# Causal attention scores of two heads at once on two 64-row tiles of TensorE, inside a two-layer MoE kernel

## What was changed

Each head's 48 data rows, 3 mask rows and 3 maximum rows now stand within 64 partitions, so that two heads share the 128 rows: an even head on rows 0 to 63, an odd one on rows 64 to 127, each multiplied by a matmul of its own with a contraction of 64 (`tile_position` (0, 0) and (64, 0)). The causal mask, a 128-row product before, becomes two products of 64 rows for each head. The image scores take two matmuls for a group where they took four. The units of the second pass are regrouped (512 columns, 384 + 128, 256 + 256), which makes 10 of them where there were 11, and two are made together. The first pass takes the maxima of four heads in one instruction for the first two query tiles, which makes 6 of them a group where there were 8. Mask rows and zero rows are written into the DRAM copies of queries and keys once, and come with the loads of the rows; a group is loaded by four DMAs.

```diff
-MASK_ROW = 64
-MAX_ROW = 96
+HALF = P // 2
+PAIRS = G // 2
+MAX_ROW = 0
+DATA_ROW = 3
+MASK_ROW = DATA_ROW + ROWS
...
-IMG = 32
+IMG = 64
...
-    out = []
-    for kc in range(KC):
-        heads = 1 if kc < 2 else kc if kc == 2 else 4
-        out += [(kc, heads, j) for j in range(0, G, heads)]
+    out = [(0, [(j, 0)]) for j in range(G)]
+    out += [(1, [(j, 1), (j, 3)]) for j in range(G)]
+    out += [(2, [(2 * pair + i, 2) for pair in range(PAIRS)]) for i in range(2)]
     return out
 UNITS = score_units()
 NU = len(UNITS)
+NC = 3
+def spans(k):
+    out, at = [], 0
+    for j, kc in UNITS[k - 1][1]:
+        out.append((j, kc, at))
+        at += S - kc * P
+    return out, at
...
-        q_rows_d = [dram(f"q_rows{b}", (ROWS, H, S), BF16) for b in range(B)]
-        k_rows_d = [dram(f"k_rows{b}", (ROWS, H, IMG + S), BF16) for b in range(B)]
+        q_rows_d = dram("q_rows", (B, DATA_ROW + ROWS, H, S), BF16)
+        k_rows_d = dram("k_rows", (B, ROWS + 3, H, IMG + S), BF16)
...
+            turned = sb("turned", [P, P + HALF], BF16, at)
+            causal_a = sb("causal_a", [P, 2, P], BF16, at)
+            causal_b = sb("causal_b", [P, 2, P], BF16, at)
+            kimg = sb("kimg", [P, B], F32, at)
+            parity = sb("parity", [P, 2], F32, at)
...
         def a_pieces(n):
-            out = [("score", n, t, hp) for t in range(KC) for hp in range(G // 2)] if n < groups else []
+            out = [("score", n, t, pair) for t in range(KC) for pair in range(1 if t < 2 else PAIRS)
+                   ] if n < groups else []
             if 1 <= n <= groups:
-                out.insert(4 if n < groups else 0, ("maxT", n - 1))
+                out.insert(3 if n < groups else 0, ("maxT", n - 1))
             return out
...
-        high_at = [8 + 6 * n for n in range(in_units)]
+        high_at = [6 + (11 * n) // 2 for n in range(in_units)]
...
-            def load_mask(b, first, last, signal):
+            def store_consts():
                 for m in range(3):
-                    sp.dma_start(kr[MASK_ROW + m:MASK_ROW + m + 1, first:last, :, IMG:].rearrange("p s j t -> p (s j) t"),
-                                 mpart[b:b + 1, m:m + 1, :].broadcast_to([1, (last - first) * G, S])
-                                 ).then_inc(signal, 16)
+                    sp.dma_start(k_rows_d[:, ROWS + m].rearrange("b h t -> b h t"),
+                                 mpart[:, m:m + 1, :].broadcast_to([B, H, IMG + S])).then_inc(masked, 16)
+                for b in range(B):
+                    sp.dma_start(q_rows_d[b, 0:DATA_ROW],
+                                 zero_row[:, :].rearrange("p (o t) -> p o t", o=1).broadcast_to([3, H, S])
+                                 ).then_inc(masked, 16)
...
-                    load_mask(b, n % SLOTS, n % SLOTS + 1, qk_in[n % SLOTS])
-                    sp.dma_start(qr[MAX_ROW:MAX_ROW + 3, n % SLOTS],
-                                 zero_row[:, :].rearrange("p (o t) -> p o t", o=1).broadcast_to([3, G, S])
-                                 ).then_inc(qk_in[n % SLOTS], 16)
-                heads = slice(g * G, (g + 1) * G)
-                sp.dma_start(qr[0:ROWS, n % SLOTS], q_rows_d[b][:, heads, :]).then_inc(qk_in[n % SLOTS], 16)
-                sp.dma_start(kr[0:ROWS, n % SLOTS], k_rows_d[b][:, heads, :]).then_inc(qk_in[n % SLOTS], 16)
+                for i in range(2):
+                    heads = slice(g * G + i, (g + 1) * G, 2)
+                    q_to = slice(HALF * i, HALF * i + DATA_ROW + ROWS)
+                    k_to = slice(HALF * i + DATA_ROW, HALF * i + DATA_ROW + ROWS + 3)
+                    sp.dma_start(qr[q_to, n % SLOTS], q_rows_d[b, :, heads, :]).then_inc(qk_in[n % SLOTS], 16)
+                    sp.dma_start(kr[k_to, n % SLOTS], k_rows_d[b, :, heads, :]).then_inc(qk_in[n % SLOTS], 16)
             def store_max(n):
                 sp.wait_ge(a_used, a_at[("maxT", n)] + 1)
-                for m in range(3):
-                    sp.dma_start(qr[MAX_ROW + m:MAX_ROW + m + 1, n % SLOTS], mrow[m * G:(m + 1) * G, n % 2, :]
+                for i in range(2):
+                    to = HALF * i + MAX_ROW
+                    sp.dma_start(qr[to:to + 3, n % SLOTS], mrow[i:3 * G:2, n % 2, :]
                                  ).then_inc(max_in[n % SLOTS], 16)
...
             store_parts(0)
+            sp.wait_ge(mask_ready, 1)
+            store_consts()
             sp.wait_ge(filled, 2)
             sp.wait_ge(trimmed, 1)
-            sp.wait_ge(mask_ready, 1)
-            load_mask(0, 0, SLOTS, masked)
+            sp.wait_ge(masked, 16 * (3 + B))
             rows_stored(0)
             load_rows(0)
...
+            pool.affine_select(out=turned[:, 0:P], in_=turned[:, 0:P], compare_op=ALU.not_equal, fill=1.0,
                                base=0, pattern=[[-1, P]], channel_multiplier=1)
-            pool.affine_select(out=causal_b[:, :], in_=causal_b[:, :], compare_op=ALU.is_ge, fill=MASKED,
+            pool.affine_select(out=causal_a[:, 0, :], in_=causal_a[:, 0, :], compare_op=ALU.is_ge, fill=MASKED,
+                               base=0, pattern=[[-1, P]], channel_multiplier=1)
+            pool.affine_select(out=causal_b[:, 0, :], in_=causal_b[:, 0, :], compare_op=ALU.is_ge, fill=MASKED,
                                base=0, pattern=[[1, P]], channel_multiplier=-1)
+            step(pool.affine_select(out=turned[:, P:], in_=turned[:, P:], compare_op=ALU.not_equal, fill=1.0,
+                                    base=0, pattern=[[-1, HALF]], channel_multiplier=1))
+            for i in range(2):
+                rows, other = slice(HALF * i, HALF * (i + 1)), HALF * (1 - i)
+                pool.affine_select(out=causal_a[rows, 1], in_=causal_a[rows, 1], compare_op=ALU.is_ge, fill=MASKED,
+                                   base=other, pattern=[[-1, P]], channel_multiplier=1)
+                last = pool.affine_select(out=causal_b[rows, 1], in_=causal_b[rows, 1], compare_op=ALU.is_ge,
+                                          fill=MASKED, base=-other, pattern=[[1, P]], channel_multiplier=-1)
+            step(last)
...
-            def score(n, t, hp):
+            def score(n, t, pair):
                 b, g = divmod(n, NG)
-                if n < SLOTS:
-                    pe.wait_ge(masked, 48)
-                pe.wait_ge(qk_in[n % SLOTS], 32 if n < SLOTS else 32 + 96)
+                pe.wait_ge(qk_in[n % SLOTS], 64 * (n // SLOTS + 1))
                 n_keys = (t + 1) * P
-                for i in range(2):
-                    j = 2 * hp + i
-                    to = a_bank(("score", n, t, hp))[:, i, :]
-                    mm(to[:, 0:n_keys], qr[:, n % SLOTS, j, t * P:(t + 1) * P],
-                       kr[:, n % SLOTS, j, IMG:IMG + n_keys], start=True, stop=False)
-                    ins = mm(to[:, t * P:n_keys], identb[:, :], causal_a[:, :], start=False, stop=True)
+                to = a_bank(("score", n, t, pair))
+                for pr in range(PAIRS) if t < 2 else (pair,):
+                    at = n_keys * pr if t < 2 else 0
+                    for i in range(2):
+                        rows = slice(HALF * i, HALF * (i + 1))
+                        mm(to[:, i, at:at + n_keys], qr[rows, n % SLOTS, pr, t * P:(t + 1) * P],
+                           kr[rows, n % SLOTS, pr, IMG:IMG + n_keys], start=True, stop=False,
+                           tile_position=(HALF * i, 0), skip_group_check=True)
+                    for part in range(2):
+                        for i in range(2):
+                            rows = slice(HALF * i, HALF * (i + 1))
+                            ins = mm(to[:, i, at + t * P:at + n_keys], turned[rows, HALF * part:HALF * part + P],
+                                     causal_a[rows, part, :], start=False, stop=(part == 1),
+                                     tile_position=(HALF * i, 0), skip_group_check=True)
                 return ins
-            def second_scores(n, k):
-                v = s_index(n, k)
-                to = bank(4 + v % 3)
+            def image_scores(n):
+                v = s_index(n, 0)
                 if v >= 3:
                     pe.wait_ge(exp_done, v - 2)
-                if k == 0:
-                    pe.wait_ge(max_in[n % SLOTS], 48 * (n // SLOTS + 1))
-                    for j in range(G):
-                        ins = mm(to[32 * j:32 * (j + 1), :], kr[:, n % SLOTS, j, 0:IMG], qr[:, n % SLOTS, j, :],
-                                 start=True, stop=True, tile_position=(0, 32 * j))
-                    return ins
-                kc, heads, j0 = UNITS[k - 1]
-                width = S - kc * P
-                for i in range(heads):
-                    mm(to[:, i * width:(i + 1) * width],
-                       kr[:, n % SLOTS, j0 + i, IMG + kc * P:IMG + (kc + 1) * P], qr[:, n % SLOTS, j0 + i, kc * P:],
-                       start=True, stop=False, skip_group_check=True)
-                    ins = mm(to[:, i * width:i * width + P], identb[:, :], causal_b[:, :],
```

(167 more changed lines are left out.)

10 lines of the change are left out of this document (4 added, 6 removed).

## The computation

```python
    k = concatenate([k_img, k_word], axis=1)      # one image key ahead of the 512 words
    scores = einsum('bhqd,bhkd->bhqk', q, k) / sqrt(8)
    causal = kj <= qi + 1
    scores = where(causal, scores, -10000.0)
    scores = scores + mask
    attn = softmax(scores, axis=-1)
    out = einsum('bhqk,bhkd->bhqd', attn, v)
...
    x = x + L0_ffn(L0_cond(x, ...))
    x = x + L1_ffn(L1_cond(x, ...))
```

## Baseline

| what | before |
|---|---|
| median of 3 runs | 382.06 us (381.38 to 382.45) |
| span of the profiled execution, first to last instruction | 379.8 us |
| mean granted TensorE clock | 0.886 |
| PE busy | 289.4 us (76%), 2765 matmuls |
| DVE busy | 262.9 us (69%) |
| ACT busy | 186.8 us (49%) |
| POOL busy | 124.9 us (33%) |

### One profiled run, no edit

One profiled execution on the slowest core, in us unless ns is written; L12 is line 12 of the kernel. 1 busy time (PEld: TensorE's weight loads), 2 busy tenths in 40 slices (PEclk: granted clock), 3 DMA queues, 4 the chain that ended last, 5 costly groups with the idle time before them and its releaser, 6 DMA issues.

```text
span 379.8 us, 8168 instructions
## 1 busy us (share of the span) xinstructions
PE 289.4 (76%) x2765; PEld 194.1 (51%) x2765; DVE 262.9 (69%) x702; ACT 186.8 (49%) x413; POOL 124.9 (33%) x161
## 2 busy tenths in 40 slices
PE   2747669999998985579699999999916375599800
PEld 1346334444454543269698666666506343288700
DVE  4386867778887677779976777777675686278503
ACT  7333045678765773247645444445392216157502
POOL 8404000011101116771653322222220278037760
PEclk9975899999999998579999999999975669599975
DMA  5669990555331323542686111110002011412114
GB/s 162 260 186 268 310 378 19 148 156 160 102 112 59 114 65 98 163 167 80 212 232 190 42 31 30 30 29 16 23 26 99 14 49 43 104 44 61 43 39 166
DMA packets 23238, 43.07 MB, mean 113 GB/s; under 512 B 4173, under 2 KB 13612, under 8 KB 23070
## 3 DMA queue, kind: packets, MB, share of 16 engines
q0 software_dynamic: 8336, 26.47, 21.0%
q1 hardware_dynamic: 13758, 13.38, 13.4%
q10 hardware_dynamic: 1104, 2.70, 1.8%
HBM read 26.99 MB, written 15.30 MB: 111 GB/s over the span
## 4 chain that ended last, share of the span: by engine, by line
PE 50%; DVE 15%; POOL 11%; DMA 10%; issue 6%; ACT 5%; SPq 1%; ACTq 1%; POOLq 0%; DVEq 0%
PE pair L1164 10%; POOL y_rows L741 6%; PE bank L1013 5%; PE bank L1035 5%; PE pair L993 5%; DMA y_rows<-y_sb,id_lead 4%; POOL x_slots L687 4%; PE bank L1185 3%; PE pair L1134 3%; DVE mA L1485 2%; PE bank L1027 2%; PE bank L1174 2%; PE bank L1016 2%; PE pair L995 2%; DMA back<-y_rows 2%
## 5 line engine op out<-in xcount | busy, mean ns | idle before, releaser
L1485 DVE TENSOR_REDUCE mA<-pair 128x2 f32<-128x256 f32 (+3 forms) x64 | 50.9, 819 | 19.1 <-PE pair L995 18.9
L670 POOL DMA_DIRECT2D w_ring<-in_L_ffn_W_dram x24 | 18.4, 769 | 121.5 <-DVE w_sb L1425 102.7
L816 ACT ACTIVATE p_ring<-bank 128x512 f32<-128x512 f32 (+1 forms) x88 | 45.5, 578 | 21.2 <-PE bank L1016 21.2
L835 ACT ACTIVATE h<-pair,cols 128x128 f32<-128x128 f32 x108 | 30.7, 375 | 42.3 <-PE pair L1134 32.9
L687 POOL DMA_INDIRECT x_slots<-sent,slot x32 | 35.4, 1108 | 33.5 <-DVE slot L1739 19.2
L1164 PE MATMUL pair<-w_sb,h 128*128 x180 | 41.3, 379 | 0.0
L725 POOL DMA_INDIRECT y_rows<-y_sb,id_now x19 | 21.4, 1124 | 56.9 <-DVE y_sb L1633 40.2
L993 PE MATMUL pair<-kr,qr 128*128 128x128 bf16 (+3 forms) x128 | 33.4, 319 | 4.3 <-DVE mA L1485 3.3
L1013 PE MATMUL bank<-qr,kr 128*128 128x512 bf16 (+3 forms) x128 | 33.1, 302 | 0.5
L1425 DVE SCALAR_TENSOR_TENSOR w_sb<-w_ring,w_sb 128x1024 f16<-128x1024 f32 x24 | 29.2, 1216 | 0.2 <-ACT w_sb L789 0.2
L835 ACT ACTIVATE h<-bank,cols 128x128 f32<-128x128 f32 x76 | 21.7, 368 | 13.6 <-PE bank L1174 6.4
(11 more groups left out here) (300 smaller groups left out, 615.8 us busy)
## 6 DMA issues: line engine op xcount, KB each, us to landing
w_ring<-in_L_ffn_W_dram POOLq DMA_DIRECT2D x24, 512.0 KB, 5.0
x_slots<-w_sb POOLq DMA_DIRECT2D x2, 2064.0 KB, 20.1
fc_sb<-in_L_ffn_c_fc_dram POOLq DMA_DIRECT2D x4, 512.0 KB, 5.9
cp_sb<-in_L_ffn_c_proj_dram POOLq DMA_DIRECT2D x4, 512.0 KB, 7.1
back<-y_rows SPq DMA_DIRECT2D x8, 256.0 KB, 3.2
kr<-k_rows SPq DMA_DIRECT2D x8, 204.0 KB
qr<-q_rows SPq DMA_DIRECT2D x8, 192.0 KB
x_slots<-w_sb ACTq DMA_DIRECT2D x1, 1290.0 KB, 6.7
```

Source lines behind the costliest of these rows:

```text
L816: act.activation(p_ring[:, w % P_RING, 0:width], bank(4 + v % 3)[:, 0:width], ACT.Exp).then_inc(exp_done, 1)
L835: ins = act.activation(to[:, c * P:(c + 1) * P], got[:, c * P:(c + 1) * P], ACT.Gelu, bias=cols[:, bass.ds(e * HC + (bias_row + c), 1)], s ...
L1485: dve.tensor_reduce(mA[:, b, t, g * G + 2 * hp:g * G + 2 * hp + 2], got[:, :, 0:(t + 1) * P], AX_X, ALU.max).then_inc(a_used, 1)
```

## On the chip

Slower: a run takes 5.6% more time than it did.

The changed kernel takes 405.21 us (median; the runs span 400.5 to 407.0) where the kernel before takes 381.96. The ratio is 1.056, with a 95% interval of 1.049 to 1.062.

The account below looks back on a forecast made before the run. TensorE was taken to set the pace. Six groups save 1.5 us each, 9 us; perhaps 1 us more from other groups against up to 1 us for stores: 382 - 9 = 373 us, between 365 and 381.

Parts of the forecast that it names:

- TensorE bounds the attention and the two tiles run side by side: Score blocks, both passes: TensorE busy 11.53 of 11.60 us; 64-row tiles streaming together halve 4.4 us a group, saving 2.2.
- The causal matmuls, doubled and paired, cost the same: Causal matmuls of a group: they double in number but pair up, so they stay at 1.8 us.
- TensorE needs about 9.3 us a group and VectorE 9.0: Engine work in a group: TensorE falls to about 9.3 us; VectorE, with two fewer reductions, to 9.0 us.
- A group takes 10.0 us, so that six save 9 us: Steady groups: imperfect overlap of two engines gives 10.0 us instead of 11.56; six groups save 1.5 us each, 9 us.
- The stores of mask and zero rows cost up to 1 us, as they come early: Start of the kernel: these stores come ahead of the first scores and may cost up to 1 us.
- If the kernel gets slower, it is because the tiles do not run side by side (396 us): Rival: nothing halved, 32 more causal matmuls make TensorE 1.8 us longer a group, 14 us over eight; slower given 0.10.

Follow-up runs that it names:

- the kernel whose start was mended: Changed kernel with loads of 48 and 3 rows, first four groups' mask rows from SBUF, constants stored behind the first maxima: 375.04 us, ratio 0.981.

## Looking back

### Why the prediction was wrong

The prediction said 373 us, from a saving of 1.5 us in each of six groups; the kernel took 405.21 us, against 381.96 before.

**The main cause of the loss: each load of the rows went from 48 to 51 partitions, and then ran on about 3 of the 16 DMA engines.** While only such loads run, the DMA engines' mean share is 0.20 (3.2 of 16) at 72 GB/s. The slow loads held back TensorE, which stood 19.6 us for the rows of the third group, and SyncE, which issues one DMA after the other: one load took up to 7.50 us to issue, against 0.38 us in the median, and the store of the maxima, which the second pass of the attention needs, stood behind them. The maxima were ready at 51.5 us and their store was issued at 71.6, so that the second pass began at 79.7 us where it had begun at 52.4. That the issue was slow because the few engines' queues were full is an inference; the traces show the issue times alone. Cutting each load into one of 48 and one of 3 rows, and nothing else, took the kernel from 405.2 to 389.0 us. Giving the kernel before loads of 46 and 2 rows, and nothing else, took it from about 382 to 421.9 us (one run), with a share of 0.13 (2.1 of 16) at 49 to 53 GB/s. The Trainium skill has the rule, in "DMA: Bandwidth & Descriptors", section "Why a DMA increments its semaphore by 16 and not by 1": a DMA is spread over the largest number of engines, at most 16, that divides the outermost dimension of both its sides. By that, 48 rows get 16 engines, 51 get 3 and 46 get 2, and the traces agree with the last two: 3.2 and 2.1 of 16 engines' share.

**The second cause: the late loads then met the clearing of the expert slots** (two DMAs of 2064 KB, for the mixture of experts behind the attention). The clearing starts when the rows of the second group are in, and fills the DMA engines at about 400 GB/s; the kernel before has issued its loads of the third and fourth groups by 33 us, the changed one issued them between 44.7 and 71.4 us. With loads of 48 and 3 rows the kernel still took 389.0 us; there PE waited 7.8 us for a group's rows and 6.4 us for the maxima. With the clearing held back as well it took 375.35 us (one run); with the masks of the start taken from SBUF and the stores of constants moved behind the first maxima instead, 375.04 us, ratio 0.981 (0.973 to 0.989) to the kernel before. Holding the clearing back alone, with the loads of 51 rows left, gave 397.8 us (one run). So the spread loads alone won 16.2 us, the held clearing alone 7.4, and both together 29.9: the two causes make each other worse. The issues of up to 7.50 us are an instance, as with only the clearing held back the same loads of 51 rows were issued in 0.5 to 1.8 us each, and with only the loads cut into 48 and 3 rows no load took over 1.1 us to issue beside the clearing.

Point by point:

- *TensorE bounds the attention and the two tiles run side by side.* Right. Two score matmuls of 512 columns take 0.21 us together, where one took 0.22. The Trainium skill says the same in "TensorEngine Tiling (Array Packing)", section "Key Properties": tiles load weights and multiply in parallel; this trace agrees by that 0.21 us.
- *The causal matmuls, doubled and paired, cost the same.* Right: four of them take 0.11 us, as two did.
- *TensorE needs about 9.3 us a group and VectorE 9.0.* Near: 9.19 and 9.16 us in a group of 10.50, in the kernel whose start was mended; 9.30 and 9.26 in the changed one.
- *A group takes 10.0 us, so that six save 9 us.* Too much: the loss to imperfect overlap was taken too small. A group takes 10.53 us at best, as PE waits 1.0 us a group for a maxima reduction (which stands behind a split of weights of 1.22 us on VectorE) and 0.2 us for the split maxima. In the changed kernel as it is, five groups average 10.83 us, because two also wait 0.6 and 0.8 us for the DMA of the maxima. From its start to its last score matmul the second pass took 90.3 us before and 85.8 us in the changed kernel, so the groups gave 4.5 us, half of what was forecast.
- *The stores of mask and zero rows cost up to 1 us, as they come early.* This is the step that failed: the whole cost of the new transfers at the start was put at up to 1 us. The first pass started 5.6 us later (40.4 for 34.8 us), the second 27.3 us later, and the kernel took 23 us more. The stores delay the first pass by about 4 us (with spread loads it started at 36.3 us, and at 32.4 with the masks taken from SBUF), but with their round trip left in and both causes cured the kernel took 375.35 us (one run), as fast as without it. The step looked at the stores alone. It did not ask what the three rows that had moved to DRAM do to the loads, which became longer by 6% in bytes and ran on a fifth of the engines, nor which transfers stood behind them in SyncE's queue, or what else used the DMA engines by then.
- *If the kernel gets slower, it is because the tiles do not run side by side (396 us).* They do; it got slower for a reason that the prediction did not have. Nor is it to its credit that the two kernels with a mended start take 375 us, near its 373: in them the last score matmul of the second pass comes 6.6 and 6.2 us earlier than before (136.2 and 136.5 for 142.7 us), but 2.5 and 1.7 us of that were won ahead of the second pass, where the prediction had no gain, and 4.1 and 4.5 us in its groups, where it had 9. In the one the first pass had started 2.4 us earlier, in the other the stretch from the start of the first pass to that of the second was 3.1 us shorter (14.5 for 17.6 us); the reason was not tested.

### What to carry to other kernels

When an edit changes the shape of a transfer, look at the row count of each DMA as well as at its bytes: cut 51 rows into 48 and 3 rather than sending them as one, and check the mean DMA share while such loads run alone. List what stands behind a transfer in its issuing engine's order and what other traffic starts on its arrival, for a load late by a few microseconds can meet a burst that it used to precede. A gain in a steady state (here 1 us a group) has to be set against the fill of the pipeline ahead of it, where every transfer is on the path.

### What the runs showed that was not expected

- The loads on few engines ran at 22 to 26 GB/s for each engine, on two as on three; but much of their cost came as issue time on SyncE (up to 7.50 us for one load, with the clearing beside them) and fell on other DMAs behind them.
- During the 400 GB/s of clearing, small transfers could take two to three times as long as elsewhere: 18.3 us for 48 KB (6.7 us ahead of the clearing), and 14.0 us for a store of 6 KB of maxima that followed the loads at once. Yet in the kernel that took 375.04 us the same store ended 5.4 us after its issue, in the same traffic; the loads ahead of it had been issued by 38 us.
- The granted TensorE clock stayed at 0.50, the 1.2 GHz level, from 34.5 to 80 us in the changed kernel, in which PE was busy for 11.0 of 45.5 us. In the kernel before it was at 0.50 until 40 us and at 1.00, the 2.4 GHz level, from 41 us, and PE had been busy for 4.8 of the 6 us from 34 to 40. The mended kernel that took 375.04 us had 0.50 from 25 to 50 us, and was faster all the same.
